# Float32 hybrid block on one core: first rows loaded in one transfer, and new step orders on all engines

**Profile.** One profiled execution on the slowest core, in us unless ns is written; L12 is line 12 of the kernel. 1 busy time (PEld: TensorE's weight loads), 2 busy tenths in 40 slices (PEclk: granted clock), 3 DMA queues, 4 the chain that ended last, 5 costly groups with the idle time before them and its releaser, 6 DMA issues.

```text
span 187.5 us, 3880 instructions
## 1 busy us (share of the span) xinstructions
PE 174.0 (93%) x1239; PEld 154.8 (83%) x1239; DVE 154.3 (82%) x469; ACT 106.4 (57%) x256; POOL 57.2 (31%) x79
## 2 busy tenths in 40 slices
PE   7969986999999999899999999999999999999970
PEld 2669955898968869778889998999989999999960
DVE  1886789888899999998989579786868567989994
ACT  2584761669285795758874890643547172563450
POOL 3655365459356460143110723000000000701110
PEclk9978999999999999999999999999999999999998
DMA  5990000000000301200000000000000000001041
GB/s 173 309 276 13 5 2 0 0 3 2 0 0 6 112 0 46 70 2 0 4 2 0 0 3 0 0 3 2 0 3 0 0 0 5 0 2 59 9 130 29
DMA packets 9841, 5.96 MB, mean 32 GB/s; under 512 B 463, under 2 KB 9438, under 8 KB 9822
## 3 DMA queue, kind: packets, MB, share of 16 engines
q1 hardware_dynamic: 9534, 5.46, 10.0%
q10 hardware_dynamic: 288, 0.26, 0.5%
HBM read 4.66 MB, written 1.05 MB: 30 GB/s over the span
## 4 chain that ended last, share of the span: by engine, by line
PE 65%; DVE 17%; issue 9%; ACT 4%; POOL 3%; DMA 1%; DVEq 0%; ACTq 0%; POOLq 0%
PE bank_o L1318 13%; PE bank_m L1245 11%; PE bank_p L1306 7%; PE bank_s L1080 5%; PE bank_s L1082 5%; PE bank_s L1081 5%; DVE spiked L960 4%; PE bank_h L1080 3%; PE bank_h L1082 2%; PE bank_h L1081 2%; PE bank_m L1124 2%; PE bank_p L1139 2%; PE bank_h L1201 2%; POOL rstd L601 2%; DVE phi L1036 1%
## 5 line engine op out<-in xcount | busy, mean ns | idle before, releaser
L1318 PE MATMUL bank_o<-vone,pt 128*128 128x128 f32 x272 | 35.4, 275 | 0.0
L1318 PEld LDWEIGHTS bank_o<-vone,pt 128*128 128x128 f32 x272 | 33.6, 192 | 0.9 <-ACT pt L808 0.4
L1245 PE MATMUL bank_m<-wd,hid 128*128 128x128 f32 x256 | 32.0, 277 | 1.0 <-DVE hid L999 0.9
L1245 PEld LDWEIGHTS bank_m<-wd,hid 128*128 128x128 f32 x256 | 30.2, 192 | 2.2 <-ACT hid L751 1.1
L799 ACT ACTIVATE phi<-phi,negm 128x1024 f32<-128x1024 f32 (+9 forms) x23 | 21.4, 931 | 17.1 <-DVE negm L1039 17.0
L738 ACT ACTIVATE relu<-bank_h 128x512 f32<-128x512 f32 (+2 forms) x44 | 20.7, 483 | 16.3 <-PE bank_h L1082 13.5
L638 POOL TENSOR_TENSOR hid<-relu 128x512 f32<-128x512 f32 (+2 forms) x9 | 9.1, 1013 | 56.9 <-ACT relu L738 56.9
L960 DVE SCALAR_TENSOR_TENSOR spiked<-y,spiked 128x512 bf16<-128x512 f32 (+2 forms) x44 | 25.0, 567 | 0.7
L1032 DVE TENSOR_SCALAR_CACHE_REDUCE phi<-bank_s 128x512 f32<-128x512 f32 (+2 forms) x27 | 16.9, 641 | 6.4 <-PE bank_s L1082 6.2
L1306 PE MATMUL bank_p<-id_sb,phi 128*128 128x128 f32 x136 | 20.1, 274 | 0.2 <-ACT phi L799 0.2
L808 ACT COPY pt<-bank_p 128x512 f32<-128x512 f32 (+3 forms) x24 | 12.0, 514 | 11.3 <-PE bank_p L1306 11.0
(11 more groups left out here) (157 smaller groups left out, 361.9 us busy)
## 6 DMA issues: line engine op xcount, KB each, us to landing
cos_sb<-in_cos SPq DMA_DIRECT2D x4, 256.0 KB, 4.1
sin_sb<-in_sin SPq DMA_DIRECT2D x4, 256.0 KB, 4.9
xs<-in_x SPq DMA_DIRECT2D x3, 256.0 KB, 5.1
out_x<-xs SPq DMA_DIRECT2D x3, 256.0 KB, 2.4
mask_sb<-in_mask SPq DMA_DIRECT2D x1, 320.0 KB, 5.8
xs<-in_x SPq DMA_DIRECT2D x2, 128.0 KB, 3.2
w_fc_sb<-in_w_fc SPq DMA_DIRECT2D x1, 256.0 KB, 5.4
wd<-in_w_down SPq DMA_DIRECT2D x1, 256.0 KB, 5.4
```

Of the source, the lines that this page charges most:

```text
L1245: last = nc.tensor.matmul(MB[:, C * t:C * t + C], hid[:, j % 2, m, P * t:P * t + P], wd[:, m, :], start=(m == 0), stop=(m == M - 1))
L1318: last = nc.tensor.matmul(O[:, C * (i % TG):C * (i % TG) + C], pt[:, n % 3, P * b:P * b + P], v[:, k, :], start=(k == 0), stop=(k == i))
```

**Timings so far.**

- median of 3 runs: 188.29 us (188.0 to 189.47)
- profiled execution: 189.29 us, span 187.5 us
- TensorE matmuls busy: 174.0 us (93%), x1239
- TensorE weight loads busy: 154.8 us (83%)
- VectorE busy: 154.3 us (82%)
- ScalarE busy: 106.4 us (57%)
- GpSimd busy: 57.2 us (31%)
- granted TensorE clock: 0.987 of full speed in the mean; 0.83 from 10 to 20 us

**Reference program.**

```python
x = x + linear_attention(layernorm(x))   # 16 heads of 8, phi = elu + 1, projection and bias
x = x + ffn(layernorm(x))                # relu(x @ W_fc.T) ** 2 @ W_proj.T, then 5 spiking steps
x = x + attention(layernorm(x))          # one head of 128, rotary, causal mask with one key ahead, softmax
x = x + ffn(layernorm(x))

# the spiking steps: mem starts at 0, y is the second product
reset = spike_fn(mem - 1); mem = 0.9 * mem + y - reset; spk = spike_fn(mem - 1)
# the result of the ffn is the mean of the five spk
```

**Modification.** The first four tiles of `x` come in one transfer instead of two, and the waits on the first half are gone. All four lists of steps are in a new order. The amount of work stays the same, but some steps move to another engine (`eT` from ScalarE to VectorE, `qn-1` from GpSimd to VectorE, `xa-2` from VectorE to ScalarE, several `sq` and `pt_copy`). The second copy of `wa` waits for the first, which another engine now makes. A step `warm` can be put in a list, and no list has one. The lists of the other three engines are left out of the diff.

```diff
@@ -122,68 +122,69 @@
 
 PLAN = {
     "pe": """
-turn-0-0 centre-0 turn-0-1 kp-0 kp-1 turn-0-2 qp-0 kp-2 turn-0-3 acc-0 qp-1 kp-3 qp-2 acc-1 eT acc-2 acc-3 qp-3 ksb
-kxt den-0 kvm den-1 fold centre-1 centre-2 qT-0 pr-0 qT-1 turn-1-0 qT-2 pr-1 f1-0-0 f1-0-1 qT-3 f1-0-2 f1-0-3 turn-1-1
-pr-2 f1-1-0 f2-0-0 f2-0-1 pr-3 turn-1-2 f1-1-1 f1-1-2 qT-4 f1-1-3 turn-1-3 f1-2-0 f1-2-1 pr-4 f1-2-2 f1-2-3 f2-1-0
-f2-1-1 f1-3-0 f2-2-0 f2-2-1 f2-2-2 f2-2-3 f1-3-1 turn-2-0 f1-3-2 f1-3-3 turn-1-4 qkv-0-0 qkv-0-1 qkv-0-2 qkv-0-3
-f2-3-0 f2-3-1 f2-3-2 f2-3-3 f1-4-0 f1-4-1 turn-2-1 f1-4-2 tqk-0-0 tqk-0-1 qkv-1-0 qkv-1-1 f1-4-3 qkv-1-2 qkv-1-3 s-0-0
-s-1-0 f2-4-0 f2-4-1 f2-4-2 pt-0-0 pt-1-0 f2-4-3 pv-0-0 s-2-0 tqk-1-0 tqk-1-1 pv-1-0 turn-2-2 pt-2-0 s-3-0 s-3-1 pv-2-0
-s-4-0 s-4-1 pt-3-0 s-5-0 pv-3-0 qkv-2-0 pt-4-0 turn-3-0 qkv-2-1 qkv-2-2 pv-4-0 qkv-2-3 pt-4-1 s-5-1 turn-2-3 s-6-0
-f1-5-0 pv-4-1 pt-5-0 pt-5-1 f1-5-1 f1-5-2 s-6-1 tqk-2-0 tqk-2-1 pv-5-0 f1-5-3 pv-5-1 s-7-0 pt-6-0 pt-6-1 s-7-1 s-7-2
-pv-6-0 pv-6-1 s-8-0 pt-7-0 pt-7-1 s-8-1 s-8-2 pv-7-0 pv-7-1 s-9-0 qkv-3-0 pt-8-0 turn-3-1 qkv-3-1 s-9-1 pt-8-1 s-9-2
-pt-8-2 pv-8-0 qkv-3-2 qkv-3-3 pv-8-1 pt-9-0 pv-8-2 pt-9-1 f1-6-0 s-10-0 pt-9-2 f2-5-0 f1-6-1 s-10-1 f2-5-1 tqk-3-0
-tqk-3-1 pv-9-0 s-10-2 pv-9-1 f2-5-2 pv-9-2 s-11-0 s-11-1 pt-10-0 pt-10-1 s-11-2 s-11-3 pv-10-0 pt-10-2 pv-10-1 f2-5-3
-pt-11-0 pv-10-2 s-12-0 s-12-1 pt-11-1 pt-11-2 s-12-2 s-12-3 pv-11-0 pv-11-1 pv-11-2 s-13-0 pt-12-0 s-13-1 pt-12-1
-turn-3-2 f1-6-2 s-13-2 s-13-3 f1-6-3 s-14-0 pv-12-0 pt-12-2 pt-12-3 pv-12-1 pt-13-0 pt-13-1 pv-12-2 pv-12-3 pt-13-2
-s-14-1 f2-6-0 pt-13-3 f2-6-1 f1-7-0 s-14-2 s-14-3 pv-13-0 pv-13-1 s-15-0 pt-14-0 f1-7-1 pv-13-2 pt-14-1 s-15-1 pv-13-3
-pt-14-2 f2-6-2 f2-6-3 f1-7-2 pt-14-3 f1-7-3 s-15-2 turn-3-3 s-15-3 pv-14-0 pv-14-1 f1-8-0 f1-8-1 pv-14-2 pv-14-3
-pt-15-0 pt-15-1 f1-8-2 f1-8-3 f2-7-0 f2-7-1 pt-15-2 f2-7-2 f2-7-3 pt-15-3 pv-15-0 pv-15-1 turn-3-4 pv-15-2 f1-9-0
-f2-8-0 f2-8-1 pv-15-3 f1-9-1 f1-9-2 turn-3-5 f1-9-3 f1-10-0 f1-10-1 f2-9-0 f1-10-2 f1-10-3 f2-10-0
+turn-0-0 centre-0 turn-0-1 kp-0 kp-1 qp-0 turn-0-2 acc-0 kp-2 turn-0-3 qp-1 acc-1 kp-3 eT qp-2 acc-2 acc-3 qp-3 kxt
+den-0 ksb kvm den-1 centre-1 centre-2 qT-0 fold pr-0 qT-1 turn-1-0 pr-1 f1-0-0 f1-0-1 qT-2 turn-1-1 f1-0-2 f1-0-3 pr-2
+qT-3 f1-1-0 f1-1-1 f2-0-0 f2-0-1 pr-3 turn-1-2 f1-1-2 qT-4 f1-1-3 f1-2-0 f1-2-1 turn-1-3 f1-2-2 f1-2-3 f2-1-0 f2-1-1
+f1-3-0 f2-2-0 f2-2-1 f2-2-2 f2-2-3 f1-3-1 f1-3-2 turn-2-0 pr-4 f1-3-3 qkv-0-0 turn-1-4 qkv-0-1 qkv-0-2 qkv-0-3 f2-3-0
+f2-3-1 f2-3-2 f2-3-3 f1-4-0 f1-4-1 turn-2-1 tqk-0-0 tqk-0-1 f1-4-2 qkv-1-0 qkv-1-1 f1-4-3 qkv-1-2 qkv-1-3 s-0-0 f2-4-0
+f2-4-1 pt-0-0 s-1-0 f2-4-2 f2-4-3 pv-0-0 pt-1-0 s-2-0 tqk-1-0 tqk-1-1 pv-1-0 turn-2-2 pt-2-0 s-3-0 s-3-1 pv-2-0 s-4-0
+s-4-1 pt-3-0 s-5-0 pv-3-0 qkv-2-0 turn-3-0 pt-4-0 s-5-1 qkv-2-1 pt-4-1 qkv-2-2 qkv-2-3 f1-5-0 f1-5-1 s-6-0 s-6-1
+f1-5-2 pt-5-0 pv-4-0 pv-4-1 pt-5-1 turn-2-3 tqk-2-0 tqk-2-1 pv-5-0 pv-5-1 f1-5-3 s-7-0 s-7-1 pt-6-0 pt-6-1 s-7-2 s-8-0
+pv-6-0 pv-6-1 pt-7-0 pt-7-1 s-8-1 s-8-2 pv-7-0 pv-7-1 s-9-0 s-9-1 pt-8-0 pt-8-1 turn-3-1 pt-8-2 pv-8-0 pv-8-1 pv-8-2
+qkv-3-0 s-9-2 f1-6-0 qkv-3-1 qkv-3-2 f1-6-1 qkv-3-3 s-10-0 f1-6-2 s-10-1 s-10-2 pt-9-0 f2-5-0 pt-9-1 pt-9-2 f2-5-1
+pv-9-0 tqk-3-0 tqk-3-1 f2-5-2 pv-9-1 pt-10-0 pt-10-1 pv-9-2 s-11-0 s-11-1 f1-6-3 s-11-2 s-11-3 f2-5-3 pt-10-2 pv-10-0
+pv-10-1 pv-10-2 pt-11-0 pt-11-1 s-12-0 s-12-1 pt-11-2 s-12-2 s-12-3 pv-11-0 pv-11-1 pv-11-2 pt-12-0 pt-12-1 turn-3-2
+pt-12-2 pv-12-0 pt-12-3 s-13-0 s-13-1 f1-7-0 s-13-2 s-13-3 f1-7-1 s-14-0 s-14-1 pv-12-1 pt-13-0 pt-13-1 pv-12-2 f2-6-0
+pv-12-3 pt-13-2 pt-13-3 f2-6-1 f2-6-2 pv-13-0 f2-6-3 pv-13-1 s-14-2 s-14-3 f1-7-2 f1-7-3 s-15-0 s-15-1 pt-14-0 pv-13-2
+pv-13-3 pt-14-1 pt-14-2 turn-3-3 pv-14-0 pv-14-1 pt-14-3 f2-7-0 f1-8-0 f1-8-1 s-15-2 s-15-3 f1-8-2 f1-8-3 f2-7-1
+f2-7-2 pt-15-0 f2-7-3 pv-14-2 pv-14-3 pt-15-1 pt-15-2 turn-3-4 pv-15-0 pt-15-3 f2-8-0 f2-8-1 pv-15-1 pv-15-2 f1-9-0
+f1-9-1 pv-15-3 f1-9-2 f1-9-3 turn-3-5 f1-10-0 f1-10-1 f2-9-0 f1-10-2 f1-10-3 f2-10-0
 """,
...
@@ -298,7 +299,7 @@
         warm, ids_ready = sem("warm"), sem("ids_ready")
 
         w_hi, w_lo, consts = sem("w_hi"), sems("w_lo", 3), sem("consts")
-        x0T_ready, kp_ready, qp_ready, x_half = sem("x0T_ready"), sem("kp_ready"), sem("qp_ready"), sem("x_half")
+        x0T_ready, kp_ready, qp_ready = sem("x0T_ready"), sem("kp_ready"), sem("qp_ready")
         eT_ready, dp_ready, ks_ready = sem("eT_ready"), sem("dp_ready"), sem("ks_ready")
         kx_ready, kxt_ready, kvm_ready, qnT_ready = sem("kx_ready"), sem("kxt_ready"), sem("kvm_ready"), sem("qnT_ready")
         ones_set, kd_ready, ksb_ready, fold_ready = (sem(n) for n in ("ones_set", "kd_ready", "ksb_ready", "fold_ready"))
@@ -385,8 +386,6 @@
         def scale_rows(eng, g):
 
             eng.wait_ge(rstd_ready[0], g + 1)
-            if g == 0:
-                eng.wait_ge(x_half, 16)
             eng.wait_ge(x_in[g], 16)
             ts = slice(TG * g, TG * g + TG)
             eng.tensor_tensor(vone[:, ts, 0:C], xs[:, ts, :], rstd[:, 0, ts].unsqueeze(2).to_broadcast([P, TG, C]),
@@ -405,6 +404,8 @@
         def copy_weights(eng, copy, k):
 
             eng.wait_ge(centred[0], 1)
+            if k:
+                eng.wait_ge(*done["wa", 0])
             a, b = ((0, 2 * C), (2 * C, 3 * C))[k]
             copy(wa[:, a:b], O[:, a:b]).then_inc(*one(done["wa", k]))
 
@@ -543,9 +544,7 @@
         def _(sp):
             x_t = x.rearrange("(t p) c -> p t c", p=P)
             o_t = out.rearrange("(t p) c -> p t c", p=P)
-            for dst, src, arrived in ((xs[:, 0:2, :], x_t[:, 0:2, :], x_half), (xs[:, 2:TG, :], x_t[:, 2:TG, :], x_in[0])):
-                sp.dma_start(dst, src).then_inc(arrived, 16)
-            for g in range(1, G):
+            for g in range(G):
                 sp.dma_start(xs[:, TG * g:TG * g + TG, :], x_t[:, TG * g:TG * g + TG, :]).then_inc(x_in[g], 16)
             for dst, src, arrived in ((RAW[1], w_fc, wf_in), (RAW[2], w_rope, wr_in),
                                       (wd[:].rearrange("p m c -> p (m c)"), w_down, wd_in),
@@ -814,13 +813,8 @@
                 if step[0] == "stats":
                     n, g = step[1:]
                     t0, nt = NORM_JOBS[n][g]
-                    if (n, g) == (0, 0):
-                        dve.wait_ge(x_half, 16)
-                    else:
-                        rows_ready(dve, n, g)
+                    rows_ready(dve, n, g)
                     for t in range(t0, t0 + nt):
-                        if (n, t) == (0, 2):
-                            rows_ready(dve, n, g)
                         last = nc.vector.bn_stats(stat[:, n, t, :], xs[:, t, :])
                     last.then_inc(bn_done[n], 1)
                     dve.wait_ge(bn_done[n], g + 1)
@@ -1087,7 +1081,9 @@
                 nc.tensor.matmul(H0[:], ones[:, 0:P], ones[:], start=True, stop=True)
             pe.wait_ge(id_in, 16)
             for step in plan["pe"]:
-                if step[0] == "centre":
+                if step[0] == "warm":
+                    nc.tensor.matmul(H0[:], ones[:, 0:P], ones[:], start=True, stop=True)
+                elif step[0] == "centre":
 
                     k = step[1]
                     bank = (O, H1, MB)[k]
@@ -1102,8 +1098,6 @@
                     g = step[2]
                     bank = (MB, H1)[g % 2]
                     if g < UNSCALED:
-                        if g == 0:
-                            pe.wait_ge(x_half, 16)
                         pe.wait_ge(x_in[g], 16)
                     else:
                         pe.wait_ge(*done["rx", g])
```

More of the change, by code:

```diff
@@ L142 @@
+pv-12-3 pt-13-2 pt-13-3 f2-6-1 f2-6-2 pv-13-0 f2-6-3 pv-13-1 s-14-2 s-14-3 f1-7-2 f1-7-3 s-15-0 s-15-1 pt-14-0 pv-13-2
+pv-13-3 pt-14-1 pt-14-2 turn-3-3 pv-14-0 pv-14-1 pt-14-3 f2-7-0 f1-8-0 f1-8-1 s-15-2 s-15-3 f1-8-2 f1-8-3 f2-7-1
+f2-7-2 pt-15-0 f2-7-3 pv-14-2 pv-14-3 pt-15-1 pt-15-2 turn-3-4 pv-15-0 pt-15-3 f2-8-0 f2-8-1 pv-15-1 pv-15-2 f1-9-0
+f1-9-1 pv-15-3 f1-9-2 f1-9-3 turn-3-5 f1-10-0 f1-10-1 f2-9-0 f1-10-2 f1-10-3 f2-10-0
 """,
     "act": """
-xa-0 wa-0 xa-1 rk-0 ek-0 rk-1 ek-1 eq-0 rk-2 ek-2 xa-3 ek-3 rq-1 eq-1 eq-2 rq-2 eT ksb eq-3 rq-3 fold w_hi-1 qT-0
@@ L145 @@
[L145 to L154, removed]
@@ L155 @@
-e-14-1 relu-7-0 relu-7-1 pt_copy-14-1 sq-7-1 relu-7-2 hi-3-3 relu-7-3 e-15-0 pt_copy-14-3 relu-8-0 sq-8-0 relu-8-1
-e-15-1 relu-8-2 y-7 pt_copy-15-3 relu-8-3 hi-3-4 sq-8-3 relu-9-0 y-8 relu-9-1 relu-9-2 hi-3-5 relu-9-3 relu-10-0
-relu-10-1 sq-10-1 sq-10-0 relu-10-2 relu-10-3 sq-10-2
+xa-0 wa-0 xa-1 ek-0 rk-0 ek-1 rk-1 xa-2 eq-0 rk-2 ek-2 xa-3 eq-1 rk-3 ek-3 rq-2 eq-2 rq-3 eq-3 w_hi-1 w_hi-2 ksb qT-0
+fold qT-1 hi-1-0 relu-0-0 relu-0-1 sq-0-0 qT-2 hi-1-1 relu-0-2 relu-0-3 sq-0-3 sq-0-2 qT-3 relu-1-0 relu-1-1 sq-1-0
@@ new lines @@
+sq-1-1 hi-1-2 relu-1-2 relu-1-3 relu-2-0 relu-2-1 hi-1-3 full-1-3 relu-2-2 sq-2-2 relu-2-3 sq-2-3 relu-3-0 sq-3-0
+relu-3-1 sq-3-1 hi-2-0 relu-3-2 sq-3-2 relu-3-3 qkv_copy-0-0 hi-1-4 qkv_copy-0-1 sq-3-3 qkv_copy-0-2 qkv_copy-0-3 y-3
```

(41 more changed lines are left out.)

**After the run.** The kernel now needs 1.9% more time.

The changed kernel takes 191.83 us (median of 4 runs, 191.45 to 192.01), the kernel before beside it 188.14 us (187.85 to 189.47). The ratio is 1.019 with an interval of 1.015 to 1.024: slower by 3.7 us by the medians, where 186.4 us was forecast. The profiled execution of the changed kernel took 191.82 us with a span of 190.0 us. The profiled execution of before was among the longest of its kernel (189.29 us against a median of 188.14 us, span 187.5 us), so the two traces lie only 2.5 us apart.

What follows compares the result with a forecast made beforehand. The prediction took TensorE to bound the kernel where the change acts. From 188.3 us it subtracted 1.8 us for fewer entries into split products and counted zero for the start, giving 186.5, taken as 186.4 us, range 184.4 to 188.6.

Steps and rivals of the forecast that it cites:

- The grouping: TensorE's new order: split products in longer runs, entered 31 times instead of 53, forecast to save 1.8 us.
- TensorE bounds the kernel: TensorE sets the time where the change acts: busy 93% of the span, no idle time from 110 to 155 us.
- only the first and the last ten microseconds are set by others: Other engines than TensorE set the time only in the kernel's first ten and last ten microseconds.
- Entering a run of split products costs 0.08 us; leaving it costs nothing: On TensorE, a split product after plain float32 work takes 0.31 us between its matmuls' starts, against 0.23 us inside a run.
- The 22 entries saved: TensorE's list enters split products 31 times instead of 53; 22 x 0.08 = 1.8 us saved.
- Zero for the start: At the start, statistics maybe 0.4 us later, one transfer issue of about 0.5 us gone, TensorE's 1.8 us wait unchanged: counted zero.
- the strongest way to the other side: Longer split runs delay work ScalarE and VectorE need; twenty-odd 0.2 us waits give 190.5 us; slower by over 1%: 0.11.
- The chances: For the whole kernel: faster by over 1% 0.47, within 1% 0.42, slower by over 1% 0.11.

**Why the prediction was wrong.**

The prediction was 186.4 us (range 184.4 to 188.6), faster. The kernel takes 191.83 us against 188.14 us.

**The main cause.** The new orders make TensorE wait longer for the other engines. Its work is the same (162.7 us against 162.8 us of matmuls at their undisturbed strides), and what it loses to waits and half-speed clock rose from 18.93 to 21.36 us in the two profiled executions, 2.43 us of the 2.5 us between their spans; 2.0 us of it lie behind the start. In both executions the clock fell to half for 3.4 us near the start. The medians lie 3.7 us apart, since most runs of the kernel before do not have this fall (20 of 26 by their mean clock, median 188.5 us; the other six 189.6 us) and three of the four of the changed kernel seem to have it (191.82 to 192.01 us; the fourth 191.45 us). The grouping, which should have paid for it all, is worth 0.2 to 0.4 us.

**TensorE bounds the kernel: right in the main.** The changed kernel's TensorE is 92% busy, and the losses on it add up to the difference. That only the first and the last ten microseconds are set by others was wrong for the kernel before already: of the 18.93 us that TensorE lost there 7.36 us lie between 24 and 76 us of its work, from about 34 to 93 us of the span. The sum had no term for this stage, and the new orders added 0.9 us to it.

**"Entering a run of split products costs 0.08 us; leaving it costs nothing": this step failed.** The long stride between the first and the second split matmul was read (0.31 us against 0.23 us), but not the stride ahead of the first. Eight records of plain work take 0.87 us up to the next plain one and 0.81 us up to a split one, so the first split matmul is recorded 0.08 us early. With 16 split products and 64 transposes added behind the kernel before, once alternating and once sorted, the two orders took 18.16 and 17.90 us with 15 entries between them: 0.017 us an entry. The 22 entries saved are worth 0.4 us at most, not 1.8 us.

**"Zero for the start": wrong by the order, right for the transfer.** With the single transfer alone, and the old orders, the kernel took 188.44 us against 188.51 us. But the new order puts the first query products ahead of the turn of row group 2, and TensorE stands still for 2.3 us in one piece, until VectorE has made the first phi. In the profiled execution its clock then fell to half (0.83 in the mean from 10 to 20 us). With only this place put back, TensorE waited 0.9 and 0.8 us with the turn between them, the clock stayed at 1.00 in the profiled execution, and the ratio to the kernel before was 1.010 (1.005 to 1.015) instead of 1.019 (1.015 to 1.024). This is about 0.9% or 1.8 us by the ratios, whose intervals just touch, 1.1 us by the medians and 1.2 us of TensorE's loss in the traces. How much of it is the clock is not settled. Three of the runs with the place put back kept a mean clock of 0.996 or more and took 190.66 to 190.83 us, against 191.45 us for the one such run of the changed kernel; the fourth had 0.988 and took 191.82 us, no less than the changed kernel at that clock. The kernel before lost its clock there too in its profiled execution, after a wait of 1.8 us, and with the single transfer it kept it after a wait just as long. Of four kernels with the new start all four profiled executions show half speed there; of four with the old start (the kernel before, the same with products added at the end, the transfer alone, and the old first half with the new second) the first two do. The Trainium skill (TensorE: Matmul & The Clock Gate, "What's actually happening") says that the clock has two states, 1.2 and 2.4 GHz, and that activity is what releases the lower one; the trace agrees as far as two levels and an idle TensorE ahead of the fall go.

**The waits were named as the strongest way to the other side and left out of the sum: this step failed too.** The prediction had "longer runs hold back what the others wait for", some twenty waits of 0.2 us or 4 us, as a rival, and nothing for them in its sum. They came at half that size. Behind the start the traces show 0.9 us more up to 76 us of work and 1.1 us more behind that, each nearly the same in every kernel that has this part of the new order. With the old lists up to the scores of row tile 7 and the new ones behind, the kernel took 190.38 us, 1.9 us more than before; the other way round 191.23 us, 2.7 us more. That the waits are there is shown; that longer runs of split products make them is not. They are of several kinds: the third split product in a row that needs one of two PSUM banks back, a turn that follows closely on the value product whose rows it turns, and GpSimd's bias work, which moved from ahead of 25 us to behind it (13.9 of 15 us busy from 25 to 40 us, against 8.3 before) and whose return to its old place brought back 0.3 to 0.4 us of TensorE's time in the trace, too little for the medians to show. TensorE's list alone cannot be the whole of it, as the four lists belong together: with seven of its waiting steps put one or two places later, in the second half, the kernel took 193.6 us, 1.8 us above the changed kernel's median (their ratios to before, 1.023 and 1.019, overlap), and TensorE's loss there rose from 2.5 to 4.2 us.

**The chances were wrong with it.** 0.47 for faster rested on the 0.08 us; with 0.017 us the sum would have been 188.3 - 0.4 = 187.9 us, no change, before any new wait. A reordering of all four engines was then given only 0.11 for slower.

**What to carry to other kernels.**

Before a pause between two kinds of instructions is counted as a price, read the strides on both sides of the border, or better the sum over a whole stretch with and without borders: a start that is recorded early makes a cost that nothing pays. Where, as here, one engine is busy over 90% and two others 57 and 82% in lists of fixed order, an order that groups that engine's work has to be charged for every result that it now asks for sooner or hands over later, and here these charges (2.0 us behind the start) were larger than the gain that was hoped for (1.8 us) and than the real one (at most 0.4 us). Compare two orders at the same amount of work done on the bounding engine and not at the same time; each stage's loss then shows by itself. Compare also runs of like clock: here the kernel before has medians of 188.5 and 189.6 us without and with the stretch at half clock, by its runs' mean clock, and a single profiled execution can be either.

**What was not expected of the hardware.**

- A split matmul of 512 columns has a stride of 0.227 us in a long run of its kind (16 products in a row) and of 0.230 and 0.235 us (the second and the third of a product) where transposes stand between the products; this, not the border, is most of the 0.26 us by which the alternating order is longer.
- A wait of TensorE near 9 to 11 us was followed by 3.4 us at half clock in some traces and not in others: 1.83 us in the kernel before with it, 1.81 us with the single transfer without it, and with it in all four traces that have the wait of 2.3 us. In the changed kernel eight records of plain float32 products then take 2.04 us; with the new lists up to row tile 7 alone, after the same wait, the clock fell 1.4 us behind the wait's end and the same eight records took 1.13 us. One of the changed kernel's runs had a mean clock of 0.996 instead of 0.987 to 0.989 and took 191.45 us instead of 191.82 to 192.01 us, so the fall costs it about 0.4 us, against 1.1 us in the kernel before.
- Delaying seven steps by 0.9 to 1.3 us each (one value product or f2 step, or that and a group of transposes), on an engine that waited at every one of them, made the kernel slower and not faster: 1.023 against 1.019 by the ratios, whose intervals overlap, and 1.7 us more of TensorE's loss behind 76 us of work in the traces.
